# A second attention whose projections rotate through six PSUM banks, with fewer table loads on ScalarE and the routing choice behind two evictions

**Profile.** The page is one execution under the profiler, slowest core; times in us unless marked ns, Lnnn a source line. Parts: engine busy times, 40 slices in busy tenths (PEclk is TensorE's granted clock), DMA queues, the critical chain, the costliest instruction groups (busy, mean ns, idle before and its releaser), DMA issues. The chain is left out here.

```text
span 3292.4 us, 59352 instructions
## 1 busy us (share of the span) xinstructions
PE 2846.8 (86%) x17728; PEld 2167.5 (66%) x17728; DVE 2213.9 (67%) x5557; ACT 1603.6 (49%) x3092; POOL 1411.3 (43%) x1606
## 2 busy tenths in 40 slices
PE   6889888888998777999989998888988957999994
PEld 4555555565565446788977776676666746888872
DVE  7877787787875785875556566666666563466664
ACT  3455445444554224566764443444344325666651
POOL 1332333233324065557225242565565343555566
PEclk9999999998999788999999999999999978999996
DMA  2121112111211336679863121333333228888885
GB/s 68 46 86 47 54 64 68 47 53 47 85 40 46 135 127 219 228 244 311 287 232 94 55 67 58 101 108 99 102 109 103 74 93 291 291 306 297 305 275 160
DMA packets 206295, 454.66 MB, mean 138 GB/s; under 512 B 28304, under 2 KB 119568, under 8 KB 204944
## 3 DMA queue, kind: packets, MB, share of 16 engines
q1 hardware_dynamic: 156816, 316.37, 28.1%
q0 software_dynamic: 49152, 134.28, 12.3%
HBM read 215.15 MB, written 234.88 MB: 137 GB/s over the span
## 5 line engine op out<-in xcount | busy, mean ns | idle before, releaser
L370 POOL TENSOR_SCALAR_AFFINE_SELECT a_pt<-a_pt 128x512 f32<-128x512 f32 (+1 forms) x320 | 178.6, 558 | 695.0 <-ACT a_pt L470 694.5
L470 ACT ACTIVATE a_pt<-a_S 128x384 f32<-128x384 f32 (+3 forms) x640 | 254.8, 452 | 262.4 <-PE a_S L767 258.8
L1778 POOL DMA_INDIRECT k_yg<-made,k_picks x224 | 224.9, 1004 | 359.9 <-DVE k_xin L1935 230.1
L1034 POOL DMA_INDIRECT slots<-f_xn,k_picks x256 | 258.2, 1008 | 240.5 <-DVE k_picks L1377 106.4
L2522 POOL DMA_INDIRECT f_yg<-made,k_picks x256 | 254.7, 995 | 171.3 <-PE f_Z L2719 87.5
L617 DVE TENSOR_REDUCE a_mx<-a_FB 128x2 f32<-128x384 f32 (+4 forms) x512 | 276.3, 590 | 57.8 <-PE a_FB L745 39.9
L739 PE MATMUL a_FB<-a_kb,a_qb 128*128 128x192 bf16 (+4 forms) x1024 | 207.9, 268 | 59.8 <-DVE a_mx L617 51.8
L767 PE MATMUL a_S<-a_qs,a_ks 97*128 97x384 f32 (+3 forms) x640 | 183.1, 365 | 34.2 <-ACT a_pt L470 19.7
L780 PE MATMUL a_PV<-a_pt,a_vv 128*32 128x192 f32 (+4 forms) x2048 | 199.7, 372 | 2.7 <-POOL a_pt L377 2.6
L2248 PE MATMUL b_FB<-b_xh,b_wl 128*128 128x512 f32 x384 | 164.8, 429 | 40.9 <-DVE b_xl L2171 28.6
L1792 POOL DMA_INDIRECT slots<-b_staged,k_picks x160 | 158.6, 991 | 85.3 <-issue 43.9
(11 more groups left out here) (398 smaller groups left out, 7650.8 us busy)
## 6 DMA issues: line engine op xcount, KB each, us to landing
f_xg<-slots SPq DMA_DIRECT2D x160, 512.0 KB, 5.9
made<-f_ye SPq DMA_DIRECT2D x160, 512.0 KB, 3.7
slots<-a_zeros SPq DMA_DIRECT2D x16, 2560.0 KB, 9.2
a_xin<-in_x SPq DMA_DIRECT2D x16, 512.0 KB, 10.1
x_after_a<-a_xres SPq DMA_DIRECT2D x16, 512.0 KB, 2.9
f_xin<-x_after_a SPq DMA_DIRECT2D x16, 512.0 KB, 4.8
f_wexp<-in_w_exp SPq DMA_DIRECT2D x8, 1024.0 KB, 13.4
bases<-f_xin SPq DMA_DIRECT2D x16, 512.0 KB, 4.3
```

What stands on the lines that cost most here:

```text
L370: ins = nc.gpsimd.affine_select(out=v[:, :, 0:P], in_=v[:, :, 0:P], compare_op=ALU.is_ge, fill=0.0, base=0, pattern=[[0, nh], [1, P]], cha ...
L470: nc.scalar.activation(pt[:, u % 4, b * w:(b + 1) * w], S[:, s_bank[2 * u + b], 0:w], ACT.Exp).then_inc(e_done, 1)
L1034: nc.gpsimd.indirect_dma_start(out=slots[s // BATCH][:, :], out_offset=bass.IndirectOffsetOnAxis(ap=picks[:, i:i + 1], axis=0), in_=xn[:, ...
L1778: nc.gpsimd.indirect_dma_start(out=yg[:, b, k, :], out_offset=None, in_=made[s // BATCH][:, :], in_offset=bass.IndirectOffsetOnAxis(ap=rou ...
```

**Old kernel.**

- median of 3 runs: 3285.7 us
- the profiled execution: 3294.1 us
- its span, first to last instruction: 3292.4 us
- TensorE busy: 2846.8 us, 86%
- VectorE busy: 2213.9 us, 67%
- ScalarE busy: 1603.6 us, 49%
- GpSimd busy: 1411.3 us, 43%
- granted TensorE clock, mean: 0.936 of full speed

**Reference program.**

```
x = x + attention_a(layernorm(x))    # 16 heads of 16: 4 causal ones, 12 with a window of 64
x = x + experts(layernorm(x))        # 16 experts in 4 groups, 2 groups and then 4 experts chosen per row, and a shared expert
x = x + attention_b(layernorm(x))    # below
x = x + experts(layernorm(x))        # the same weights again
```

```
q = h @ Wq + bq;  k = h @ Wk + bk;  v = h @ Wv + bv;  gate = sigmoid(h @ Wg + bg)
local = softmax(causal(q_chunk @ k_chunk.T / sqrt(D))) @ v_chunk
cross = q_chunk @ state;   state = state + k_chunk.T @ v_chunk
out = ((local + cross) * gate) @ Wo + bo
```

**Patch.**

1. The uses of front and routing no longer alternate in `FB`. A table `BANK` gives each its bank out of six: `Y0`, `Y1`, `F0`, `F1`, `P0`, `P1`. `bank_free` waits for the last use of the same bank. The transposes and `q0`, `q1` go to `Y`, and `v0`, `k1`, `v2`, `k3`, `rX` and `g1` to `PV`. TensorE gets waits that keep the shared banks apart: the transposes for the copy of the last output product, `v0` and `k1` for the gating of the value products, the state products for the evictions of `rX` and `g1`, the first output product for that of `q1`.
2. On VectorE, `v2` is evicted ahead of the residual's first half, and the choice moves from slot 12 to slot 13, behind both.
3. ScalarE loads the table with logarithm and exponential by hand: once at the start of either attention, and in each pass behind the last gate.

```
+                nc.scalar.preload_act_table_set("natural_log_exp_and_others")
                 iterations(act, body)
...
+    BANK = {("T", 0): "Y0", ("T", 1): "Y1", ("q", 0): "Y0", ("q", 1): "Y1", ("q", 2): "F0", "rT0": "F1", "rT1": "F0",
+            ("q", 3): "F1", ("k", 0): "F0", "rL": "F1", ("v", 0): "P0", ("k", 1): "P1", ("v", 1): "F0", ("k", 2): "F1",
+            ("v", 2): "P0", ("k", 3): "P1", ("v", 3): "F0", ("g", 0): "F1", "rX": "P0", ("g", 1): "P1", ("g", 2): "F0",
+            ("g", 3): "F1"}
...
-    MOMENT_SLOT, RLOG_SLOT, SCALE_SLOT, GROUP_SLOT, CHOOSE_SLOT, PLACE_SLOT, TABLE_SLOT = 15, 1, 2, 10, 12, 17, 18
+    MOMENT_SLOT, RLOG_SLOT, SCALE_SLOT, GROUP_SLOT, CHOOSE_SLOT, PLACE_SLOT, TABLE_SLOT = 15, 1, 2, 10, 13, 17, 18
...
+        def bank(use):
+            name = BANK[FRONT[use] if isinstance(use, int) else use]
+            return {"F": FB, "P": PV, "Y": Y}[name[0]][:, int(name[1])]
...
+                        if front and e == FRONT_SLOT[-1]:
+                            nc.scalar.preload_act_table_set("natural_log_exp_and_others")
+
+                nc.scalar.preload_act_table_set("natural_log_exp_and_others")
                 iterations(act, body)
...
+                        for i in FRONT_AT.get(e, ()) if front and FIN_SLOT <= e < FIN_SLOT + 2 else ():
+                            front_use(s + 1, 1 - par, i)
                         if core and FIN_SLOT <= e < FIN_SLOT + 2:
...
-                        for i in FRONT_AT.get(e, ()) if front else ():
+                        for i in FRONT_AT.get(e, ()) if front and not FIN_SLOT <= e < FIN_SLOT + 2 else ():
...
-                    if use >= 2:
-                        pe.wait_ge(f_act if USES[use - 2] == "act" else f_dve, emptied(use - 2))
+                    for last in [u for u in range(use) if USE_BANK[u] == USE_BANK[use]][-1:]:
+                        pe.wait_ge(f_act if USES[last] == "act" else f_dve, emptied(last))
...
                         pe.wait_ge(m_done, s + 1)
+                        if s + 1 < nseq:
+                            pe.wait_ge(gated, ev(s + 1, DT, 2))
...
+                    if c == "T":
+                        at_least(pe, ye_done, ev(s - 2, 1, 0))
+                    if (c, k) in (("v", 0), ("k", 1)):
+                        at_least(pe, gated, ev(s - 1, DT, k + 2))
...
+                            if e == O_SLOT:
+                                pe.wait_ge(f_dve, emptied(USE_NO[s - 2, "rX"] if s >= 2 else USE_NO[s, FRONT.index(("v", 2))]))
+                            else:
+                                pe.wait_ge(f_act, emptied(USE_NO[s, FRONT.index(("g", 1))]))
...
+                            if k == 0 and front:
+                                pe.wait_ge(f_act, emptied(USE_NO[s + 1, FRONT.index(("q", 1))]))
```

More of the change, by code:

```diff
@@ L1586, in phase_b @@
     ROUTE_AT = {6: ("rT0", "rT1"), 8: ("rL",), 16: ("rX",)}
-    USES, USE_NO = [], {}
+    BANK = {("T", 0): "Y0", ("T", 1): "Y1", ("q", 0): "Y0", ("q", 1): "Y1", ("q", 2): "F0", "rT0": "F1", "rT1": "F0",
+            ("q", 3): "F1", ("k", 0): "F0", "rL": "F1", ("v", 0): "P0", ("k", 1): "P1", ("v", 1): "F0", ("k", 2): "F1",
+            ("v", 2): "P0", ("k", 3): "P1", ("v", 3): "F0", ("g", 0): "F1", "rX": "P0", ("g", 1): "P1", ("g", 2): "F0",
+            ("g", 3): "F1"}
+    USES, USE_NO, USE_BANK = [], {}, []
     for s in range(-1, nseq + 1):
@@ L1592, in phase_b @@
                 USES.append("act" if FRONT[i][0] in "qkg" else "dve")
+                USE_BANK.append(BANK[FRONT[i]])
             for kind in ROUTE_AT.get(e, ()) if s >= 1 else ():
@@ L1595, in phase_b @@
                 USES.append("dve" if kind == "rX" else "act")
+                USE_BANK.append(BANK[kind])
     def filled(s, i):
@@ L1837, in front_use @@
                     act.wait_ge(f_done, filled(s, i))
-                    src = FB[:, USE_NO[s, i] % 2]
+                    src = bank(i)
                     if c == "T":
@@ L1854, in route_use @@
                     act.wait_ge(f_done, filled(s, kind))
-                    src = FB[:, USE_NO[s, kind] % 2]
+                    src = bank(kind)
                     if kind == "rL":
@@ L2063, in place @@
                     dve.wait_ge(f_done, filled(s, "rX"))
-                    ranks = FB[:, USE_NO[s, "rX"] % 2]
+                    ranks = bank("rX")
                     start = cnt if s % BATCH else regs0
@@ L2252, in bank_free @@
                 def bank_free(use):
-                    if use >= 2:
-                        pe.wait_ge(f_act if USES[use - 2] == "act" else f_dve, emptied(use - 2))
+                    for last in [u for u in range(use) if USE_BANK[u] == USE_BANK[use]][-1:]:
+                        pe.wait_ge(f_act if USES[last] == "act" else f_dve, emptied(last))
                 def route_use(s, kind):
-                    dst = FB[:, USE_NO[s, kind] % 2]
+                    dst = bank(kind)
                     bank_free(USE_NO[s, kind])
@@ L2283, in front_use @@
                     c, k = FRONT[i]
-                    dst = FB[:, USE_NO[s, i] % 2]
+                    dst = bank(i)
                     bank_free(USE_NO[s, i])
+                    if c == "T":
+                        at_least(pe, ye_done, ev(s - 2, 1, 0))
+                    if (c, k) in (("v", 0), ("k", 1)):
+                        at_least(pe, gated, ev(s - 1, DT, k + 2))
                     if c == "T":
```

**Forecast.** TensorE, busy 2846.84 of 3292.4 us, was taken as the bound through its work, clock and gaps. Waits 61.1, clock 18.5 and first attention 17 sum to 96.6 saved, giving 3189 us, range 3155 to 3225.

**Effect.** Change in run time: -3.8%.

| | before | changed |
|---|---|---|
| median | 3285.5 us (8 runs, 3280.3 to 3292.5) | **3160.0 us** (8 runs, 3156.4 to 3167.0) |
| ratio, 95% interval | | 0.962, 0.9607 to 0.9633 |
| the profiled execution (its span) | 3294.1 us (3292.4) | 3161.4 us (3159.6) |

That is 125.5 us less, where 96.6 were forecast. In a later comparison the same changed kernel had a median of 3169.1 beside 3284.2 (ratio 0.964, 0.9618 to 0.9662), 115.1 less. So some 10 us of the surplus of 29 differ between two measurements of the same pair, and some 20 want a cause.

What follows compares the result with a forecast made beforehand.

Steps and rivals of the forecast that it cites:

- The waits of the second attention: TensorE's bank and operand waits there: 37.2 + 7.8 + 27.1 saved, less 3.5 and 7.5, makes 61.1 us.
- 1.5 left for `xl`: Second attention, TensorE's wait for the low half of `x`: 28.6 us falls to 1.5, 0.5 in each table pass.
- the tie: Second attention, rank product: TensorE and the choice arrive together at about 2158.8; charged 0.25 in 14 passes, 3.5 us.
- the softmax wait: Second attention, three passes with a table: VectorE 2.5 us later against TensorE, costing 7.5 us; wait near 6.
- The clock of the second attention: Ten passes without a table reach full clock, 572 us instead of 590.5: 18.5 saved, ends 0 and 18.5.
- The first attention: Two table loads fewer per pass end TensorE's 19.4 us score waits: 17 us saved, ends 0 and 19.4.
- Rival 3: First attention gains nothing, VectorE's reductions taking the 17 us back: 3206 us, chance 0.05.
- Rival 4: First attention's clock moves too, returning half of 41 us: 3169 us, or costing as much, 3209; chance 0.05.
- The sum: Whole kernel: 61.1 + 18.5 + 17 = 96.6 us saved, forecast 3189 us, chance 0.61.
- Rivals 1, 2 and 5: Second attention: clock stays swinging, 3208, 0.17; bank waits return at rank product, 3234, 0.08; late choice slows, 3315, 0.02.
- Rival 6: No change, since other work ends at the same time as each wait: 3286 us, chance 0.02.

Runs made afterwards that it cites:

- the two pairs that differ by it alone: First attention's preload added to the kernel before: 3263.2 us, ratio 0.9936; removed from the changed kernel: 3183.9 us, 14.8 above it.
- the table work in pieces: Changed kernel with VectorE's packing for the table split into pieces placed in the next pass: 3148.7 us, ratio 0.9591.
- preloads alone: Kernel before plus the second attention's table preloads only, with two banks and the old order: 3243.3 us, ratio 0.987.
- order alone: Kernel before plus VectorE's new order only (evictions ahead of residuals, choice one step later), with two banks: 3259.9 us, ratio 0.9926.
- the kernel without preloads: Changed kernel without its three table preloads, keeping six banks and the new order: 3228.0 us, ratio 0.9833.

**Why the prediction was right, and where it was too small.**

*The waits of the second attention*, 61.1 forecast: idle time fell from 88.1 to 26.9, 61.2. That the sums agree so closely is luck, but the parts were near too: 1.5 left for `xl` where nothing was left, the tie at 0.25 a pass where 0.31 was paid, the softmax wait 2.5 dearer, as in two passes of three (3.49 and 3.51 to 6.01 and 6.02; the third went from 2.60 to 5.82). One reason was incomplete: the tie was put down to the new place of the choice, but the old place makes the same wait for `v2`'s bank.

*The clock of the second attention*, 18.5 forecast, was the term that came out too small. Beyond the idle time 31.2 was saved (92.4 - 61.2), 12.7 more, and the sum had left out two things. The half-clock time fell by 54.6: 44.3 of it stood in the ten plain passes and is all gone, and the three passes with a table, which the forecast did not look at, went from 30.7 to 20.5. And a gap costs more than its row (below): of two passes at 1.00 the one before takes 57.20 and the one now 51.47, so 5.73 was saved for 4.87 of idle time, in each of ten passes. How the 31.2 divides depends on the price of half-clock time. At half of it the clock gave 27.3, the most it can be; at what the ten plain passes lost, 18.5 for 44.3, it gave 23. So the clock was worth 4 to 9 more than 18.5, above the upper end that the prediction set, and the gaps 4 to 8 more than their rows, which the prediction put at nothing.

What spoke against this term was the Trainium skill's TensorE: Matmul & The Clock Gate, section "A second HAM failure mode: psum-queue depth-cycling": a kernel that cycles through banks with many short idles can swing between the clock's levels. By that rule the term was 0. The trace agrees where the idles stay: with two banks and 5.5 us of them in a pass, plain passes swing between 1.00 and 0.94. Six banks leave 0.65 us, and all ten plain passes run at 1.00, so the term was not 0.

*The first attention*, 17 forecast: the wait for the exponentials is gone, as said, 19.4 in the earlier trace rows. The line is worth 24 in the stage by the mean of all traces, and 15 to 19 in the medians of the two pairs that differ by it alone. The pairs don't exclude 24: the interval of the first runs from 12.8 to 29.2. Nor does the difference show behind that stage: from its last Ln to the second attention's first scores all fourteen traces take 790 to 798 us, with no order by this line. Rival 3 (nothing gained there) is refuted. Rival 4 (its clock moves too) is, too, in its cause: the half clock there moves by 30 us from kernel to kernel, whatever its loads.

*The sum.* 92.4 in the second attention and 24 in the first (15 to 19 by the medians) are 107 to 116; the two comparisons measured 115.1 and 125.5. Against 96.6 the surplus is 13 in the second attention, from clock and gaps, up to 7 in the first, and the rest, up to 18, no edit explains.

*Rivals 1, 2 and 5* wanted half clock in plain passes, bank waits back at the rank product, or a late choice that costs 14 us for each us. Plain passes ran at 1.00, and the wait for the choice was 0.31. But the mechanism of the last is there, near at hand: with the table work in pieces TensorE waited 1.6 and 1.7 longer for the choice in two passes. Rival 6 wanted no change, and the ratio's interval ends at 0.9633.

**What to carry to other kernels.**

Where a bank wait names an eviction, look for what stands ahead of that eviction on its engine and for who else wants the bank: moving the eviction and giving the user another bank heal the same wait, so their gains don't add. Count the clock over every pass that has a gap, not only over those that can be compared with a good one; here each us of idle time taken away returned another 0.5 us, of clock and of what a gap costs beyond its row (31.2 / 61.2). When a long wait of one pass in four is left, cut the work behind it into pieces that fit the waits which the engine has anyway, check what waits behind them (here the choice) for lateness, and look at what the other engines do beside each piece (here the addition on GpSimd).

**What the runs showed of the hardware.**

*A gap costs more than its row.* A pass without any wait takes 50.49 with TensorE busy throughout; one at the same clock with two gaps (0.34 and 0.31) takes 51.47, so 0.65 of idle time cost 0.98; one of the earlier trace rows with four gaps of 5.5 in all takes 57.20, so that they cost 6.7. That is 0.17 to 0.3 for each gap on top of what its row shows; the two waits removed one by one gave 0.12 and 0.23.

*The same gaps give different clocks from pass to pass.* With 0.65 us of idle time in a pass all plain passes are at 1.00; with 2.56, of which at most 1.9 in one gap, six of ten are at 1.00 and four at 0.97, nearly in turns; with 3.7, of which 2.7 in one gap (preloads alone), nine of ten are at 0.97; with 3.8, of which at most 1.9 in one gap (order alone), six are at 0.97 and four at 1.00; with 5.5 they spread over 1.00, 0.97 and 0.94. Only the mean over several passes says what such gaps cost.

*A table load is 1.28 us, and the next activation follows at once.* ScalarE in the kernel without preloads:

```profile
1863.08 1.28 ACT L1925 ACT_TABLE_LOAD   x1
1864.37 0.20 ACT L1925 ACTIVATE b_rlnv<-b_rvar 128x4 f32<-128x4 f32 x1
1864.60 1.28 ACT L1927 ACT_TABLE_LOAD   x1
1865.89 0.20 ACT L1927 ACTIVATE b_rguess<-b_rlnv 128x4 f32<-128x4 f32 x1
```

The Trainium skill's ScalarE: Activation LUTs, section "What ACT_TABLE_LOAD costs", gives the same 1283 ns and 1380 ns of drain besides, 2.66 us for a switch. By it two loads would hold this engine an estimated 5.3 us. In this trace the activation begins 0.01 behind the load's end, and the second load 0.03 behind the activation before it, so the measurement decides: 2.6.
